# Causal attention maxima and scores on PE row tiles of 64, diagonal blocks masked four at a time, and a routing chain moved ahead of its tables

## The chip, the cores and the metric

One core of one Trainium2 chip. The metric is the device time of the whole program in microseconds; lower is better. Below, PE is the matmul engine (PEld its weight loads), DVE, ACT and POOL the vector, scalar and GpSimd engines, SP the queue that issues the DMAs.

## The reference

Two blocks over `x` of shape (4, 1024, 128). Block 0 is linear attention and a dense mixture of experts, and the change doesn't touch it. Block 1 is an attention with 16 heads of 8 elements and four "future" positions per query, and then two Kronecker-factored expert layers with top-2 routing. What matters here:

```
attn = einsum('bhtd,bhsd->bhts', q, k) * hs ** -0.5        # causal: s <= t
full = [causal part of attn, four future logits of each query]
sm = softmax(full);  x = x + (sm_causal @ v + sm_future @ v_future) @ W_proj.T

def kmoe(x, W_router, A, B, scale, bias, ...):
    logits = x @ W_router.T
    vals, idx = top_k(logits, 2);  probs = softmax(vals)
    Y = einsum('nkoi,nij,nkpj->nkop', A[idx], xs, B[idx])
    return einsum('nkop,nk->nop', Y, probs) * scale + bias
```

## The kernel before

The program is a chain of stages with a barrier behind each; the stages touched are `attention` and the first call of `route` (tag "ru").

**Attention.** For each of 4 batches the 16 heads go in 4 groups of 4 heads, so there are 16 groups in all; T = 1024 is 8 tiles of 128. Queries and keys are split into three bf16 parts each, and six products of parts are stacked along the contraction: tile QS holds 6 x 8 = 48 rows of query parts, KS the key parts in the same order, one such stack per head, in partitions 0 to 47. KM = 96 rows are used for a maximum's matmul, rows 48 to 95 being zeros, and KA = 99 for a score's: rows 96 to 98 of QS carry minus the row's shift in three bf16 parts, and those of KS are ones.

*Pass 1, the maxima* (`maxima`, line 1157). For each query tile t, each half of the keys up to it and each head, one matmul writes up to 512 scores of 128 queries into one of two PSUM banks (4 and 5, in turn), and where the piece holds the diagonal block a second matmul (line 1161, identity by LATER) adds -1e30 above the diagonal. DVE reduces the bank to one number per query (line 1031). That is 48 units per group, and matmul u waits until reduction u - 2 is done (`max_taken`). Then DVE takes the larger of the halves and of the future logits (MX, SHIFT, MG), PE transposes MG, DVE splits the negated shift in three bf16 parts (NEGM), and SP writes these by three DMAs into rows 96 to 98 of QS (line 997).

*Pass 2, scores and values.* A group has 12 units of (key tile, half of the queries). Per unit PE makes the scores of the four heads in two pairs (line 1211, banks 0 to 3), ACT takes the exponential of each pair (line 1131), POOL masks the diagonal block (line 1094), and PE multiplies by the values (line 1186: four heads, each on 32 columns of the array, fp32, which leave 8 records). Sums of a half are copied by ACT, transposed by PE (line 1197) and kept.

*Their order on PE* is written out by hand. Pass 1 of the next group runs between the steps of pass 2 of this one:

```
PER_UNIT, LEAD = NM // NU, 14
ORDER = ("first scores", "maximum", "second scores", "maximum", "values", "maximum", "maximum")
```

"values" are those of the unit before. LEAD says that 14 maxima of the next group are done before a group begins. Groups 0 to 15 form a loop over batches with the last batch outside it. Before the loop, all maxima of group 0 and 14 of group 1 run alone; in the last group no maxima are left.

*Loads.* SP reads the part stacks with 12 DMAs per group (six rows of QS, six of KS, line 991), each of 8 partitions x 4 heads x 1024. The first load waits for the zeros and ones that DVE, ACT and POOL write (lines 1021, 1104, 1072); the stage's first maximum waits for the load.

**Routing** (`route`, line 1627 on). In the first call DVE first clears LOW and makes the rest parts of the expert tables (`split.subtract_first`, line 1619, behind ACT's `round_off`, which waits for the tables' DMA), and only then takes the logits: top 2, differences, indices, one-hots, weights (lines 1679 to 1710). ACT's one exponential of that chain (line 1724) stands behind `round_off` and its half of the copy into XT (line 1722). POOL makes `subtract_second` (line 1624) and the other half of that copy (line 1670). PE then transposes the one-hots (lines 1737, 1739), and DVE copies them out (lines 1714, 1715).

Of the kernel before, what the change touches and what calls it, by code (L numbers as in the profile page):

```python
# [23 lines left out]
P = 128  # L24
# [668 lines left out]
GH = 4  # L693
# [7 lines left out]
KM = 96  # L701
# [244 lines left out]
MAX_UNITS = [(t, half, h) for t in range(NC) for half in range(t // HB + 1) for h in range(GH)]  # L946


def attention(nc, m, c, scratch):
# [5 lines left out]
    set_dve, set_act, set_pool, v_laid = (m.sem("at_" + n) for n in ("set_dve", "set_act", "set_pool", "v_laid"))  # L955
# [7 lines left out]
    LOADS = 2 * NT  # L963
# [15 lines left out]
    with nc.Block() as block:  # L979

        @block.sync
        def _(sp):
            def load(b, g):

                sp.wait_ge(score_mm, (b * NG + g + 1) * (2 * NU))
                for tile, qk, rows in ((c.QS, 0, ROW_Q), (c.KS, 1, ROW_K)):
                    for r, part in enumerate(rows):
                        src = scratch.qk[GH * g * HS:GH * (g + 1) * HS,
                                         bass.ds(b + (part * 2 + qk) * B, 1), :].rearrange(
                            "(h d) o t -> d h (o t)", d=HS)  # L990
# [21 lines left out]
            sp.wait_ge(set_act, 2 * NG - 1)  # L1012
            sp.wait_ge(set_pool, NG)
# [3 lines left out]
            sp.wait_ge(shift_rows, 16 * NS * B * NG)  # L1017

        @block.vector
        def _(dve):  # L1020
            nc.vector.memset(c.QS[:, 0, :, :], 0.0).then_inc(set_dve, 1)
# [3 lines left out]
            def reduce(b, g, units):  # L1025

                for u in units:
                    t, half, h = MAX_UNITS[u]
                    w = min(512, (t + 1) * P - 512 * half)
                    dve.wait_ge(max_mm, (b * NG + g) * NM + u + 1)  # L1030
                    nc.vector.reduce_max(c.MP[:, t, half, h:h + 1], c.PS[:, 4 + u % 2, 0:w], X_AXIS  # L1031
                                         ).then_inc(max_taken, 1)

            def group(b, g, last_one):
# [6 lines left out]
                for dst in (C4(c.SHIFT, b)[:, :, GH * g:GH * g + GH], c.MG[:, :, :].rearrange("p h n -> p n h")):  # L1041
                    last = nc.vector.tensor_tensor(dst, c.MX[:, :, :], C4(c.FMAX, b)[:, :, GH * g:GH * g + GH],
# [1168 lines left out]
```

## Time and profile before

| | us |
|---|---|
| median of 3 runs | 2072.68 (2071.99 to 2081.3) |
| profiled execution, own time | 2070.88 |
| its span, first to last instruction | 2069.2 |
| attention, first instruction to last group's end | 839.4 to 1482 |
| of it: maxima alone | 854.3 to 892.8 |
| one steady group | 34.88 |
| first routing | 1673.3 to 1720.2 |

Times are of one profiled execution, in us from the span's start. A busy share is an average over stages with different limits; a row of a timeline gives start, duration, engine, line, operation, output and inputs, and in brackets how long the engine sat idle before and what released it. Matmuls overlap: the distance from start to start is what one costs, not its duration.

### The profile page before, as it was taken

The page shows a single profiled execution, that of the slowest core. Times are in us where ns is not written, and L with a number is a line of the kernel's source. Part 1 is how long each engine was busy: PE and PEld are TensorE (multiplying, and loading weights), DVE is VectorE, ACT ScalarE, POOL GpSimd, SP SyncE. Part 2 cuts the span into 40 slices and gives each one's busy share as a digit, 9 for nine tenths or more (in the row PEclk, how much of TensorE's full clock was granted, in tenths as well). Part 3 has the DMA queues.
Part 4 walks back from the last instruction along what each step waited for, and adds up shares of the span by engine and source line. Part 5 has one row for each costly group of instructions (what it writes and reads, how often), then busy time and mean ns, then how long its engine had stood idle before and what let it go on. Part 6 is the DMA issues. An engine that isn't in the chain of part 4 may idle for free. (4 is left out here: it accounts for less than half of the span.)

```text
span 2069.2 us, 43971 instructions
## 1 busy us (share of the span) xinstructions
PE 1563.8 (76%) x16440; PEld 908.9 (44%) x16440; DVE 1209.2 (58%) x2820; ACT 774.0 (37%) x1080; POOL 398.6 (19%) x669
## 2 busy tenths in 40 slices
PE   5665589999999577589889889979566625768775
PEld 3333356666665233133333333323155514665675
DVE  3677645555555588577667667767289645231441
ACT  2111122222222244546445546555533243343341
POOL 1455400000000233312112112211223321001100
PEclk8777789999999899689899999999877758999888
DMA  4000000000000133311111111100122270104011
GB/s 132 0 0 0 0 1 0 0 0 0 0 0 0 54 121 122 81 25 25 17 22 28 17 24 26 22 13 1 58 76 76 58 160 3 44 4 83 2 20 29
DMA packets 90537, 69.68 MB, mean 34 GB/s; under 512 B 49792, under 2 KB 72192, under 8 KB 89728
## 3 DMA queue, kind: packets, MB, share of 16 engines
q1 hardware_dynamic: 89552, 66.75, 13.5%
q8 instruction: 117, 1.92, 0.4%
q10 hardware_dynamic: 816, 0.59, 0.1%
q14 instruction: 52, 0.43, 0.1%
HBM read 43.79 MB, written 23.13 MB: 32 GB/s over the span
## 5 line engine op out<-in xcount | busy, mean ns | idle before, releaser
L1031 DVE TENSOR_REDUCE MP<-PS 128x1 f32<-128x512 f32 (+3 forms) x768 | 394.1, 552 | 175.1 <-PE PS L1161 119.9
L1131 ACT ACTIVATE PT<-PS 128x1024 f32<-128x1024 f32 (+3 forms) x384 | 297.4, 812 | 197.4 <-PE PS L1211 196.5
L1157 PE MATMUL PS<-KS,QS 96*128 96x512 bf16 (+3 forms) x768 | 252.8, 354 | 67.8 <-DVE MP L1031 36.2
L1211 PE MATMUL PS<-QS,KS 99*128 99x512 bf16 (+3 forms) x768 | 193.6, 336 | 22.0 <-ACT PT L1131 13.6
L1157 PEld LDWEIGHTS PS<-KS,QS 96*128 96x128 bf16 x768 | 72.8, 99 | 301.2 <-DVE MP L1031 245.9
L1094 POOL TENSOR_SCALAR_AFFINE_SELECT PT<-PT 128x256 f32<-128x256 f32 x256 | 104.5, 409 | 508.2 <-ACT PT L1131 506.6
L582 DVE TENSOR_TENSOR HH<-PS,SG 128x1024 f32<-128x1024 f32 x72 | 88.2, 1224 | 145.7 <-PE PS L676 134.8
L1186 PE MATMUL PS<-PT,VG 128*32 128x512 f32 (+3 forms) x1536 | 168.3, 511 | 2.3 <-POOL PT L1094 1.3
L630 ACT ACTIVATE SG<-PS 128x1024 f32<-128x1024 f32 x72 | 72.9, 1023 | 253.9 <-PE PS L670 253.9
L659 PEld LDWEIGHTS PS<-WD,HH 128*128 128x128 f32 x1152 | 138.7, 192 | 30.6 <-issue 30.6
L676 PE MATMUL PS<-HT,WU 128*128 128x512 f32 x288 | 136.7, 597 | 11.0 <-DVE HH L582 11.0
L659 PE MATMUL PS<-WD,HH 128*128 128x128 f32 x1152 | 138.9, 275 | 0.0
L670 PE MATMUL PS<-HT,WG 128*128 128x512 f32 x288 | 137.9, 602 | 0.0
L1161 PE MATMUL PS<-LATER,IDENTB 128*128 128x128 bf16 x512 | 115.3, 233 | 0.0
L227 POOL TENSOR_TENSOR VE<-MV,EPS 128x2 f32<-128x2 f32 x80 | 15.6, 195 | 437.8 <-DVE MV L219 437.2
L1941 ACT COPY AG<-PS 128x512 f32<-128x512 f32 x64 | 68.2, 1202 | 69.4 <-PE PS L1771 41.3
L1211 PEld LDWEIGHTS PS<-QS,KS 99*128 99x128 bf16 x768 | 66.4, 100 | 60.5 <-ACT PT L1131 26.6
L574 DVE SCALAR_TENSOR_TENSOR Y<-PS,CW,Y 128x128 f32<-128x128 f32 x256 | 72.1, 344 | 32.7 <-PE PS L659 32.7
L676 PEld LDWEIGHTS PS<-HT,WU 128*128 128x128 f32 x288 | 54.6, 191 | 83.2 <-issue 66.0
L245 PE MATMUL PS<-IDENT,O 128*128 128x128 f32 x96 | 20.4, 322 | 87.2 <-DVE O L365 57.6
L1882 DVE TENSOR_TENSOR BG<-PS,WGT 128x512 f32<-128x512 f32 x64 | 68.7, 1209 | 17.8 <-PE PS L1771 15.9
L245 PE MATMUL PS<-IDENT,XN 128*128 128x128 f32 x96 | 25.3, 388 | 65.9 <-DVE XN L237 65.9
(263 smaller groups left out, 2676.3 us busy)
## 6 DMA issues: line engine op xcount, KB each, us to landing
future_v<-VF SPq DMA_DIRECT2D x8, 1024.0 KB, 4.2
VF<-future_v SPq DMA_DIRECT2D x8, 1024.0 KB
qk_parts<-PARTS SPq DMA_DIRECT2D x24, 256.0 KB, 2.6
QS<-qk_parts SPq DMA_DIRECT2D x96, 64.0 KB
KS<-qk_parts SPq DMA_DIRECT2D x96, 64.0 KB
HD<-ht_mid SPq DMA_DIRECT2D x8, 512.0 KB, 19.2
h<-H SPq DMA_DIRECT2D x8, 256.0 KB, 2.4
H<-h SPq DMA_DIRECT2D x8, 256.0 KB
```

Source lines behind the costliest of these rows:

```text
L582: nc.vector.tensor_tensor(c.HH[:, e % 2, :, :], c.PS[:, 4:6, :], c.SG[:, e % 2, :, :], ALU.mult).then_inc(mul_done, 1)
L630: nc.scalar.activation(c.SG[:, e % 2, :, :], c.PS[:, k:k + 2, :], ACT.Silu).then_inc(silu_done, 1)
L659: last = nc.tensor.matmul(c.PS[:, OUT_BANK[e], b * P:(b + 1) * P], c.HH[:, e % 2, k, b * P:(b + 1) * P], c.WD[:, e, k, :], start=(k == 0), ...
L670: last = nc.tensor.matmul(c.PS[:, 2 * (e % 2) + k, :], c.WG[:, e, k * P:(k + 1) * P], HT, start=True, stop=True)
L676: last = nc.tensor.matmul(c.PS[:, 4 + k, :], c.WU[:, e, k * P:(k + 1) * P], HT, start=True, stop=True)
L1031: nc.vector.reduce_max(c.MP[:, t, half, h:h + 1], c.PS[:, 4 + u % 2, 0:w], X_AXIS).then_inc(max_taken, 1)
L1094: nc.gpsimd.affine_select(out=diagonal, in_=diagonal, compare_op=ALU.is_ge, fill=0.0, base=0, pattern=[[0, 2], [1, P]], channel_multiplier ...
L1131: nc.scalar.activation(c.PT[:, u % 2, p, :, 0:w], c.PS[:, 2 * p:2 * p + 2, 0:w], ACT.Exp).then_inc(exp_done, 1)
L1157: last = nc.tensor.matmul(c.PS[:, 4 + u % 2, 0:w], c.QS[0:KM, slot, h, t * P:(t + 1) * P], c.KS[0:KM, slot, h, 512 * half:512 * half + w], ...
L1161: last = nc.tensor.matmul(c.PS[:, 4 + u % 2, w - P:w], c.IDENTB[:, :], c.LATER[:, :], start=False, stop=True)
L1186: last = nc.tensor.matmul(c.PS[32 * h:32 * h + 32, 6, o:o + w], c.VG[:, g % 2, s, h, :], c.PT[:, u % 2, h // 2, h % 2, 0:w], start=(s == 0 ...
L1211: mm = nc.tensor.matmul(c.PS[:, h, 0:w], c.KS[0:KA, g, h, s * P:(s + 1) * P], c.QS[0:KA, g, h, first:first + w], start=True, stop=True)
```

## The change

Two heads share a tile of QS and KS: even heads in partitions 0 to 63, odd heads in 64 to 127. Each head has its 48 rows and right behind them the three shift rows (KM = 48, KA = 51), with no zeros between. Its matmuls so use 64 rows of the array, at row 0 or row 64. QS and KS have half the size. Ones for rows 48 to 50 are written by two DVE memsets of 32 partitions each (32 to 63 and 96 to 127), and SP's first load waits for both; the loads and the shift rows are cut in two, one DMA for the even and one for the odd heads, so 24 and 6 per group.

The 48 units of maxima become 40 off-diagonal ones, with one matmul and no mask, and 8 diagonal ones at the group's end: four matmuls of 128 x 128, one for each query tile of a half against its own key tile, and one matmul of the identity by LATER4 (LATER four times side by side, 512 columns) on all 128 rows. DVE reduces such a bank to four numbers. MP has a third plane for them, and MX is one reduction over three planes.

In the first routing, DVE clears LOW and makes the rest parts after the one-hots are weighed, and ACT takes the exponential first.

```diff
-KM = 96
+KM = NT * HS
 KA = KM + NS
...
-MAX_UNITS = [(t, half, h) for t in range(NC) for half in range(t // HB + 1) for h in range(GH)]
+MAX_UNITS = [(t, half, h) for t in range(1, NC) for half in range((t - 1) // HB + 1) for h in range(GH)]
+MAX_UNITS += [(None, half, h) for half in range(HALVES) for h in range(GH)]
+
+def head_rows(tile, h, g, n):
+
+    z = 64 * (h % 2)
+    return tile[z:z + n, g, h // 2, :]
...
                         src = scratch.qk[GH * g * HS:GH * (g + 1) * HS,
                                          bass.ds(b + (part * 2 + qk) * B, 1), :].rearrange(
-                            "(h d) o t -> d h (o t)", d=HS)
-                        sp.dma_start(tile[r * HS:(r + 1) * HS, g, :, :], src).then_inc(qk_loaded[g], 16)
+                            "(j e d) o t -> e d j (o t)", d=HS, e=2)
+                        for e in range(2):
+                            z = 64 * e + r * HS
+                            sp.dma_start(tile[z:z + HS, g, :, :], src[e]).then_inc(qk_loaded[g], 16)
...
                 for n in range(NS):
-                    dst = c.QS[KM + n:KM + n + 1, g, :, :].rearrange("o h t -> o (h t)")
-                    sp.dma_start(dst, c.NEGM[:, g % 2, n, :]).then_inc(shift_rows, 16)
+                    for e in range(2):
+                        z, rows = 64 * e + KM + n, NC * GH // 2
+                        dst = c.QS[z:z + 1, g, :, :].rearrange("o j t -> o (j t)")
+                        sp.dma_start(dst, c.NEGM[rows * e:rows * (e + 1), g % 2, n, :]).then_inc(shift_rows, 16)
...
+            sp.wait_ge(set_dve, 2)
             for g in range(NG - 1):
-                sp.wait_ge(set_dve, 1)
-                sp.wait_ge(set_act, 2 * g + 1)
-                sp.wait_ge(set_pool, g + 1)
                 load(0, g)
...
-            nc.vector.memset(c.QS[:, 0, :, :], 0.0).then_inc(set_dve, 1)
+            for e in range(2):
+                nc.vector.memset(c.KS[64 * e + 32:64 * e + 64, :, :, :], 1.0).then_inc(set_dve, 1)
+            nc.vector.tensor_copy(c.LATER4[:, :, :], bcast(c.LATER[:, :].unsqueeze(1), [P, HB, P])
+                                  ).then_inc(set_dve, 1)
...
-                nc.vector.tensor_tensor(c.MX[:, :, :], c.MP[:, :, 0, :], c.MP[:, :, 1, :], ALU.max
-                                        ).then_inc(top_done, 1)
+                nc.vector.reduce_max(c.MX[:, :, :], c.MP[:, :, :, :].rearrange("p k n h -> p n h k"), X_AXIS
+                                     ).then_inc(top_done, 1)
...
-            for g in range(NG):
-                nc.gpsimd.memset(c.KS[0:KM, g, :, :], 0.0).then_inc(set_pool, 1)
...
-                    diagonal = half == t // HB
-                    last = nc.tensor.matmul(c.PS[:, 4 + u % 2, 0:w], c.QS[0:KM, slot, h, t * P:(t + 1) * P],
-                                            c.KS[0:KM, slot, h, 512 * half:512 * half + w],
-                                            start=True, stop=not diagonal)
-                    if diagonal:
-                        last = nc.tensor.matmul(c.PS[:, 4 + u % 2, w - P:w], c.IDENTB[:, :], c.LATER[:, :],
+                    q, k = head_rows(c.QS, h, slot, KM), head_rows(c.KS, h, slot, KM)
+                    if t is None:
+                        for n in range(HB):
+                            at_ = slice((HB * half + n) * P, (HB * half + n + 1) * P)
+                            nc.tensor.matmul(c.PS[:, 4 + u % 2, n * P:(n + 1) * P], q[:, at_], k[:, at_],
+                                             start=(n == 0), stop=False)
+                        last = nc.tensor.matmul(c.PS[:, 4 + u % 2, :], c.IDENTB[:, :],
+                                                c.LATER4[:, :, :].rearrange("p n k -> p (n k)"),
                                                 start=False, stop=True)
+                    else:
+                        w = min(512, t * P - 512 * half)
+                        last = nc.tensor.matmul(c.PS[:, 4 + u % 2, 0:w], q[:, t * P:(t + 1) * P],
+                                                k[:, 512 * half:512 * half + w], start=True, stop=True)
...
             if first:
-                nc.vector.memset(c.LOW[E1:P, :, :], 0.0)
-                split.subtract_first(dve)
                 dve.wait_ge(set_up, 1)
...
             last.then_inc(s["weighed"], 1)
+            if first:
+                nc.vector.memset(c.LOW[E1:P, :, :], 0.0)
+                split.subtract_first(dve)
...
+            act.wait_ge(s["diff"], 1)
+            nc.scalar.activation(c.PR[:, :, 1:2], c.PR[:, :, 1:2], ACT.Exp).then_inc(s["exp"], 1)
             if first:
                 split.round_off(act)
                 act.wait_ge(xt_loaded[0], 16 * 4)
                 nc.scalar.copy(c.XT[:, 0, :, :].rearrange("p n (k f) -> p f n k", f=4), XL[:, 0, :, :, :])
-            act.wait_ge(s["diff"], 1)
-            nc.scalar.activation(c.PR[:, :, 1:2], c.PR[:, :, 1:2], ACT.Exp).then_inc(s["exp"], 1)
```

How instructions stand on PE between the values of two units near a group's end (before: line 1157 a maximum's matmul, 1161 its mask, 1211 scores, 1186 values):

```order
371 L1186 MATMUL PS<-PT,VG 32x512 x4
372 L1155 REGISTER_ALU
373 L1157 MATMUL PS<-KS,QS 128x512
374 L1161 MATMUL PS<-LATER,IDENTB 128x128
375 L1155 REGISTER_ALU
376 L1157 MATMUL PS<-KS,QS 128x512
377 L1161 MATMUL PS<-LATER,IDENTB 128x128
378 L1208 ISA
379 L1211 MATMUL PS<-QS,KS 128x512 x2
```

The same place in the changed kernel (1165 the four diagonal blocks, 1167 their mask, 1222 scores, 1197 values):

```order
296 L1197 MATMUL PS<-PT,VG 32x512 x4
297 L1160 REGISTER_ALU
298 L1165 MATMUL PS<-KS,QS 128x128 x4
299 L1167 MATMUL PS<-LATER,IDENTB 128x512
300 L1160 REGISTER_ALU
301 L1165 MATMUL PS<-KS,QS 128x128 x4
302 L1167 MATMUL PS<-LATER,IDENTB 128x512
303 L1219 ISA
304 L1222 MATMUL PS<-QS,KS 128x512 x2
```

All eight last units of a group stand so; in the 40 others line 1161 is gone and nothing stands in its place. On DVE, the first routing's chain in the changed kernel:

```order
L1690 COPY LG<-PS 128x256
L1694 MAX TOP<-LG 128x8 x4
L1697 TENSOR_TENSOR PR<-TOP 128x4
L1700 MAX_INDEX TIX<-TOP,LG 128x8 x4
L1703 CAST TIF<-TIX 128x8
...
L1721 TENSOR_TENSOR BG<-BG,PR 128x256 x2
L1725 MEMSET LOW 64x2048
L1632 TENSOR_TENSOR BG<-BG,TWO 128x2048 x2
```

The last two rows, the memset and the tables' subtractions, stood ahead of the first of these rows.

## Rows read from the trace of the kernel before

**Rows 1.** The page's busy times: us (share of the span) x instructions
```profile
PE 1563.8 (76%) x16440; PEld 908.9 (44%) x16440; DVE 1209.2 (58%) x2820; ACT 774.0 (37%) x1080; POOL 398.6 (19%) x669
```
**Rows 2.** Stretches: length, busy of PE, PEld, DVE, ACT, POOL; clock, DMA share, GB/s
```profile
854.30:892.80 38.50, 31.61 (x109) 8.33 (x109) 31.19 (x69) 10.41 (x3) 1.67 (x6) 0.50 0.25 45
1086.49:1121.37 34.88, 31.80 (x236) 12.66 (x233) 26.40 (x56) 20.40 (x34) 7.21 (x20) 1.00 0.14 24
1456.75:1481.10 24.35, 20.67 (x150) 5.67 (x147) 0.00 (x0) 19.18 (x33) 6.41 (x16) 1.00 0.00 1
...
1730.00:1760.00 30.00, 17.34 (x1043) 14.98 (x1031) 12.42 (x12) 14.54 (x13) 0.00 (x0) 1.00 0.02 4
```
**Rows 3.** Timeline of PE in a steady group: start, us
```profile
1100.33 1.06 PE L1186 MATMUL PS<-PT,VG 128*32 128x512 f32 x8
...
1101.79 0.61 PE L1197 MATMUL PS<-IDENT,OF 128*128 128x128 f32 x4
1102.23 0.60 PE L1211 MATMUL PS<-QS,KS 99*128 99x512 bf16 x2
...
1103.64 1.06 PE L1186 MATMUL PS<-PT,VG 128*32 128x512 f32 x8
1104.64 0.61 PE L1157 MATMUL PS<-KS,QS 96*128 96x512 bf16 x2
1105.08 0.60 PE L1211 MATMUL PS<-QS,KS 99*128 99x512 bf16 x2
1105.81 0.39 PE L1157 MATMUL PS<-KS,QS 96*128 96x512 bf16 x1
1106.04 0.60 PE L1211 MATMUL PS<-QS,KS 99*128 99x512 bf16 x2
1106.47 0.38 PE L1157 MATMUL PS<-KS,QS 96*128 96x512 bf16 x1
1106.79 1.06 PE L1186 MATMUL PS<-PT,VG 128*32 128x512 f32 x8
...
1110.10 1.06 PE L1186 MATMUL PS<-PT,VG 128*32 128x512 f32 x8
```
**Rows 4.** Timeline of DVE, the same cycle
```profile
1105.07 2.52 DVE L1031 TENSOR_REDUCE MP<-PS 128x1 f32<-128x512 f32 x4 [0.76 <-PE PS L1157]
```
**Rows 5.** Line 2024 from 1900 to 1910: durations ns min/median/max, starts, forms
```profile
L2024 PE MATMUL PS<-HD,XT x75: 747/758/763, 1899.3 to 1909.7; 64*64 64x256 f32 x75
```
**Rows 6.** Groups of instructions by form: busy us, mean ns, idle before
```profile
L805 DVE TENSOR_REDUCE FUT<-FP 128x512 f32 x28 | 17.3, 678 | 1.0
```
**Rows 7.** Timeline of attention's start, DVE, SP and PE
```profile
839.89 1.76 DVE L1021 MEMSET QS<- 128x2048 uint32 x1 [2.26 <-PEq L72]
...
843.08 2.04 SPq L991 DMA_DIRECT2D QS<-qk_parts  x6
...
854.17 0.29 PE L1157 MATMUL PS<-KS,QS 96*128 96x128 bf16 x1 [21.03 <-DMA KS<-qk_parts]
```
**Rows 8.** Timeline of PE, the last eight maxima of group 0 begin and are past
```profile
877.81 1.21 PE L1157 MATMUL PS<-KS,QS 96*128 96x512 bf16 x2
...
883.68 0.27 PE L1157 MATMUL PS<-KS,QS 96*128 96x128 bf16 x1 [0.27 <-DVE MP L1031]
```
**Rows 9.** Timeline of the first routing
```profile
1705.43 7.43 POOL L1670 COPY XT<-HD 128x4096 f32<-128x4096 f32 x1 [5.46 <-DMA HD<-ht_mid]
...
1706.52 6.37 DVE L1701 TENSOR_SCALAR PR<-PR 128x4 f32<-128x4 f32 x1 [5.05 <-ACT PR L1724]
...
1719.01 1.21 DVE L1715 COPY OHTW<-PS 64x1024 f32<-64x1024 f32 x1
```
**Rows 10.** Line 997, the shift rows' DMAs: issue ns min/median/max, landing
```profile
L997 SPq DMA_DIRECT2D QS<-NEGM x48: 503/584/817, 887.1 to 1453.3; - x48
...
DMA to landing us min/median/max: 1.7/1.8/3.4
```

More of the change, by code:

```diff
@@ L1028, in reduce @@
                     t, half, h = MAX_UNITS[u]
[L1029 removed]
                     dve.wait_ge(max_mm, (b * NG + g) * NM + u + 1)
[L1031 to L1032 removed]
+                    if t is None:
+                        dst = c.MP[:, HALVES, HB * half:HB * half + HB, h]
+                        src = c.PS[:, 4 + u % 2, :].rearrange("p (n k) -> p n k", n=HB)
+                    else:
+                        dst, src = c.MP[:, half, t, h:h + 1], c.PS[:, 4 + u % 2, 0:min(512, t * P - 512 * half)]
+                    nc.vector.reduce_max(dst, src, X_AXIS).then_inc(max_taken, 1)
             def group(b, g, last_one):
@@ L1037, in group @@
                 dve.wait_ge(max_taken, (b * NG + g + 1) * NM + 2)
-                nc.vector.tensor_tensor(c.MX[:, :, :], c.MP[:, :, 0, :], c.MP[:, :, 1, :], ALU.max
-                                        ).then_inc(top_done, 1)
+                nc.vector.reduce_max(c.MX[:, :, :], c.MP[:, :, :, :].rearrange("p k n h -> p n h k"), X_AXIS
+                                     ).then_inc(top_done, 1)
                 dve.wait_ge(top_done, done(b, NG, g))
-                for dst in (C4(c.SHIFT, b)[:, :, GH * g:GH * g + GH], c.MG[:, :, :].rearrange("p h n -> p n h")):
-                    last = nc.vector.tensor_tensor(dst, c.MX[:, :, :], C4(c.FMAX, b)[:, :, GH * g:GH * g + GH],
-                                                   ALU.max)
-                last.then_inc(shift_done, 1)
+                future = C4(c.FMAX, b)[:, :, GH * g:GH * g + GH]
+                nc.vector.tensor_tensor(c.MG[:, :, :, :].rearrange("p e j n -> p n j e"),
+                                        c.MX[:, :, :].rearrange("p n (j e) -> p n j e", e=2),
+                                        future.rearrange("p n (j e) -> p n j e", e=2), ALU.max).then_inc(shift_done, 1)
+                nc.vector.tensor_tensor(C4(c.SHIFT, b)[:, :, GH * g:GH * g + GH], c.MX[:, :, :], future, ALU.max)
                 dve.wait_ge(shift_t, done(b, NG, g))
@@ L1099, in _ @@
         def _(act):
-            for g in range(NG):
-                if g:
-                    nc.scalar.copy(c.QS[:, g, :, :], bcast(c.ZERO[:, 0:1].unsqueeze(2), [P, GH, T])
-                                   ).then_inc(set_act, 1)
-                nc.scalar.copy(c.KS[KM:P, g, :, :], bcast(c.ONES[KM:P, 0:1].unsqueeze(2), [P - KM, GH, T])
-                               ).then_inc(set_act, 1)
             credit(act, [exp_done, exp_done, of_out, nd_out])
@@ L1210, in scores @@
                             h = 2 * p + k
-                            mm = nc.tensor.matmul(c.PS[:, h, 0:w], c.KS[0:KA, g, h, s * P:(s + 1) * P],
-                                                  c.QS[0:KA, g, h, first:first + w], start=True, stop=True)
+                            mm = nc.tensor.matmul(c.PS[:, h, 0:w], head_rows(c.KS, h, g, KA)[:, s * P:(s + 1) * P],
+                                                  head_rows(c.QS, h, g, KA)[:, first:first + w],
+                                                  start=True, stop=True)
                         mm.then_inc(score_mm, 1)
-                    pe.wait_ge(shift_rows, (b * NG + g + 1) * (16 * NS))
+                    pe.wait_ge(shift_rows, (b * NG + g + 1) * (32 * NS))
                     for u in range(NU):
```

25 lines of the change are left out of this document (13 added, 12 removed).

## The prediction

> **What bounds the kernel now.** I read in this order: the engines' busy shares, to see that no engine fills the span [rows 1]; the table of stretches, which shows the stages that the change touches [rows 2]; then PE and DVE in order of time inside one group of heads, because only there can be seen which wait ends last. A group of four heads takes 34.88 us at the full granted clock (1.00, that is 2.4 GHz), with PE busy 31.8 and DVE 26.4 of it: PE is the fuller one, but not alone.
>
> Below, V is the product with the values, S a pair of score matmuls, M a maximum's matmul, L the mask's matmul (LATER), D a diagonal unit of the change. A group has twelve V, and from V to V it goes in cycles of two S and four M. In the cycle from 1103.64 to 1106.79 [rows 3] PE does V (1.00 until the next start), two M (0.22 each), S (0.43), then waits until 1105.81 for a bank. DVE began the first reduction at 1105.07, does one in 0.61 [rows 4], and PE sees its bank free 0.74 after its start. The second bank so comes free at 1105.68 + 0.74 = 1106.42, and PE, slowed by the second S, is there at 1106.47. **PE and DVE set this cycle together**: whatever shortens S here gains 0.05 us at most. Only cycles in which PE never waits, as the one from 1100.33 to 1103.64, give back what is taken from PE.
>
> **The change, part by part.**
>
> *Work counts.* Per group DVE reduces the same widths in the same order: units of 512 stand again where they stood, and the eight last are now D, with four outputs of 128. A reduction of 512 with 64 outputs takes 0.68 [rows 6], so I price four outputs at nothing; its bounds are -0.02 and +0.1. On PE the bf16 columns are the same as well: 32 L of 128 go (28 of them from the 40 units that stay off D), and each of the eight D has four products of 128 and one L of 512. The gain is not in work but in overlap.
>
> *Overlap.* The two S of a pair stand in rows 0 to 63 and 64 to 127 and write different banks. That tiles overlap is seen in the 64x64 tiles of line 2024: 75 records of 256 fp32 columns in 10 us [rows 5]. The four fp32 transposes of 128 columns at 1101.79 take 0.44, 0.11 each [rows 3], twice what 128 bf16 columns take at 0.22 for 512. So 75 records of 256 need 75 x 0.21 = 16 us one after another. So a pair of S of 512 should take 0.22 instead of 0.43, and two M behind a V, which have unlike rows, 0.22 instead of 0.44.
>
> *Switches.* D puts an L of 128 rows between tiles of 64. A switch of tile shape is priced by V: from M's start to V's is 1106.79 - 1106.47 = 0.32, of which 0.22 is M's pitch [rows 3], so 0.10. V to M is 1.00; V's 8 records of 512 fp32 columns at twice the bf16 pitch, four tiles abreast, take 8 x 0.43 / 4 = 0.86, so 0.14 with the four staggered starts. I take **0.10 a switch**, the bounds are 0 and 0.17 (all that a matmul lasts beyond its pitch: 0.39 - 0.22).
> The Trainium skill (TensorEngine Tiling (Array Packing), Key Properties) says that changing the tiling mode drains the engine, and so speaks against putting L between tiles. The row shows 0.10 and not the whole 0.17; a drain to the end would be rival 3.
>
> *Cycles of a steady group.* D lasts 4 x 0.06 (128 bf16 columns, half of 0.11) + 0.10 + 0.22 + 0.10 = 0.66 on PE, where M stood with 0.22 or M and L with 0.28. Two cycles hold four D each: 1.00 + 4 x 0.66 + 2 x 0.22 - 0.05 = 4.03, PE alone; before they took 3.15 (1103.64 to 1106.79) and 3.31 (to 1110.10). **That is +0.88 and +0.72.** The cycle at 1100.33, where PE never waits, loses two S halves (-0.44), four L (-0.24), one M (-0.16) and gains two switches around its transposes (+0.2): -0.64. In the nine others PE has 2.2 (S) + 1.4 (24 L) + 1.1 (M abreast) = 4.7 less to stream, but most of it only lengthens waits for DVE. Walking each from the reduction's start as above, the two with 512-wide units at the end give 0.05, the one whose last M are 256 wide beside S of 512 gives 0.4, the group's first 0.25, the other five 0.1 to 0.3: -1.65. **Sum: +1.60 - 0.64 - 1.65 = -0.7 us a group.** 15 groups carry maxima of a later one: -10.0. With switches at 0 the two D cycles are held by DVE at about 3.6 and a group gains 1.6; at 0.17 its 17 switches cost 1.2 more and it loses 0.5.
>
> *Last group.* No maxima; PE 20.7 and ACT 19.2 of 24.4 us [rows 2]. Six cycles of 512 columns with PE a bit ahead of ACT give 0.2 each: -1.2 (0 to -2.5).
>
> *Start of attention.* Before, the first load left at 843.08, 3.2 us after DVE's start, and the first M ran at 854.17 [rows 7], 11.1 later. Now SP waits for two memsets on DVE of 4096 words each. One of 2048 words takes 1.76 [rows 7], so 7.0 for both from 839.89: the load leaves at 847.0. It is 24 transfers instead of 12 with the same bytes; I take the same 11.1 (bounds 8 and 15). M starts at 858.1: **+4.0** (+1 to +8). The memsets of KS on POOL and the copies on ACT that fall away were beside this path.
>
> *First stretch* (all maxima of group 0 and 14 of group 1, clock 0.50 throughout [rows 2]). The last eight units took 883.68 - 877.81 = 5.9 [rows 8]. As D at 1.2 GHz they take 8 x (0.43 + 0.43 + 2 x 0.13) = 9.0. The 54 others lose L, about 0.11 of a pair's ping-pong with DVE in 21 pairs: -2.3. **+0.8.**
>
> *Shift rows.* SP issues 6 transfers of 0.58 instead of 3, the last lands 1.8 later [rows 10]: 5.3 us after the numbers are ready, against some 7 us until the next group's scores. Queued behind them are the loads (24 now, some 10 us), needed a group later. Costed at 0; the cover left is 1.5 us, and where a landing takes its longest (3.4) the scores wait.
> *MX* reduces 96 numbers instead of comparing 32 (+0.1), but MG is written first (-0.1): 0.
>
> *Routing chain.* Before, DVE's chain stood behind the tables' DMA and subtractions, and two of its small steps waited behind POOL: line 1701 lasts 6.37 and ends with POOL's copy [rows 9]. Now it runs at 1674 to 1681, when DVE and POOL have nothing, and memset and subtractions follow while the tables are still on their way. What ends last then is POOL's copy of XT, at 1705.43 + 7.43 = 1712.86, since its transfer lands at 1705.4 as before; the stage ended at 1719.01 + 1.21 = 1720.22. **-7.4** (-5 to -8).
>
> **The sum**: -7.4 + 4.0 + 0.8 - 10.0 - 1.2 = -13.8, against the profiled execution's own 2070.88 (span 2069.2): 2057.1, so **2057**. The median of the three runs is 1.8 above that execution; I leave it out. A difference under 0.5%, 10.4 us, can't be told from none here.
>
> **The rivals.**
> 1. *Switches hide* behind weight loads: 15 groups gain 1.6, not 0.7: 2043. For it: the idle of V's switch may be V's own fp32 weights. Against: 0.10 stands at every V. Chance 0.13.
> 2. *The group stays where it is*: D's cycles or late shift rows eat the gain, routing alone is left: 2057 + 10 = 2067. For it: 1.5 us of cover, and 4.03 counts no wait. Chance 0.15.
> 3. *The drain is whole*, 0.17 a switch: 15 x 1.2 = 18 more, 2075. Against: V's rows. Chance 0.06.
> 4. *Slower: the two row tiles don't overlap* (same PSUM partitions, other bank). Then S keeps 0.43 and M stays serial: D cycles +0.43 each, the one at 1100.33 +0.6, the others about 1.0 together, +2.5 a group, last group +1.2: 2057 + 38.7 = 2096. It decides from 1.6 us a group on. For it: the tiles seen in rows 5 differ in columns too. Against: no row shows such a limit, and 16 us of streaming in 10 is not far from what two column halves alone would give, so the rows leave it open. Chance 0.07.
> The Trainium skill (TensorE: Matmul & The Clock Gate, Part 3) measures 3.07 times for four row tiles abreast, which speaks against this rival; no run shown here has that case.
> 5. *Slower: the clock falls.* The first stretch stayed at 0.50 with PE busy 31.6 of 38.5 us; the loop's PE now streams less. PE streams some 20 us a group after the change at 2.4 GHz; at 1.2 GHz that is 40 and its switches 5, some 46 us a group by this estimate, and five such groups give 2117. Against: 1730 to 1760 keeps 1.00 with PE busy 17.3 of 30 [rows 2]. Chance 0.05.
>
> **How the numbers follow.** The forecast's case has 0.54, and reaches by its bounds from 2048 to 2066; about 0.08 of it lies above 2060.5, where faster by 0.5% ends. Faster: 0.46 + 0.13 = 0.59, rounded to 0.60. Same: 0.08 + 0.15 + 0.06 = 0.29, given as 0.28. Slower: 0.12. The range goes down to rival 1 with its start bound, 2038, and up to rival 3 with the start's +4, 2079; rivals 4 and 5 and the tails lie outside.
>
> **What would show it.** Right: S of a pair start within 0.01 us of each other; a steady group of 34.2 us at clock 1.00; two V-to-V cycles near 4.0, the one with the transposes near 2.7; first M at about 858; PE's transposes in routing at about 1681 less the shift of the stages before, and the stage ended by POOL. Wrong: D's L starting 0.06 after its last 128 columns (rival 1); S pairs 0.43 long (4); a clock under 0.9 inside the loop (5); scores of a new group waiting for the DMA of QS (2).

## The result, and the profile after

The changed kernel takes 2131.4 us (median of 4 runs, 2121.49 to 2135.96) against 2073.6 for the kernel before: ratio 1.027, with a 95% interval of 1.0239 to 1.0301. It is **slower by 2.7%**, where 2057 was forecast and faster held 0.60 of the chance. The profiled execution has a span of 2129.6 us, 60.4 over the one of before. Here and below a median is of all executions and a ratio only of those in the faster of the two states that a kernel can run in; of experiment 3 two of four, the profiled one among them, were in the slower state, the profiled one 0.4% above a fast one.

The page's busy times (as [rows 1]) and the row of the granted clock, in 40 slices of the span:

```profile
PE 1594.5 (75%) x16409; PEld 882.3 (41%) x16440; DVE 1214.2 (57%) x2822; ACT 751.6 (35%) x1073; POOL 384.2 (18%) x665
...
PEclk8777799999998998566678786697868866999887
```

The busy times hardly moved. The clock row, a digit for 53 us, has mostly 6 to 8 all through attention (slices 17 to 29), where the kernel before kept 1.00 in a steady group [rows 2]. The table of stretches shows it closer. A group's **mark** is here the DVE copy that begins its shift row (`parts[:, 0, :]`, line 1068 of the changed kernel); there are 16. The first row is of the kernel before and goes from its first mark to its last; the second is the same of the changed kernel, the others go through two of its groups; columns as in [rows 2].

```profile
885.96:1450.89 564.93, 492.92 (x3451) 191.21 (x3455) 396.69 (x839) 307.61 (x504) 105.66 (x290) 0.95 0.12 20
...
899.92:1514.84 614.92, 524.53 (x3423) 161.83 (x3457) 400.49 (x840) 310.06 (x504) 105.11 (x290) 0.74 0.07 19
926.97:944.04 17.07, 14.74 (x124) 5.63 (x128) 12.75 (x31) 9.70 (x16) 2.84 (x7) 1.00 0.01 3
944.04:967.93 23.89, 21.55 (x113) 5.43 (x106) 14.06 (x28) 10.97 (x18) 4.36 (x13) 0.50 0.12 35
967.93:985.00 17.07, 14.78 (x124) 5.65 (x128) 12.75 (x32) 9.66 (x16) 2.84 (x7) 1.00 0.01 2
985.00:1008.89 23.89, 21.55 (x113) 5.42 (x107) 14.05 (x28) 11.06 (x18) 4.36 (x13) 0.50 0.12 35
```

Before, the same 15 groups took 564.93 us at a mean clock of 0.95, and a steady group kept 1.00 throughout [rows 2]. Now six of the 15 groups take about 40.96 (40.87 to 41.05), of which 17.07 at 2.4 GHz and 23.89 at 1.2 GHz; the others take 37.5 to 47.4, and none is at full clock throughout. Between the marks PE stands at 1.2 GHz for 313.8 us by the clock's records, against 61.5 before; the mean in a row tells the same, since 2 x (1 - 0.74) x 614.92 = 320. PE does not stand idle for long before the clock falls: from 926.97 to 1008.89, with two stretches at either level, its longest gap is 0.70 us. The 50.0 us that the 15 groups lost are five sixths of the 60.4.

**Where the clock is full, the change does what was forecast.** The two cycles with diagonal units as a stretch, at clock 1.00, and PE in them in order of time:

```profile
1101.58:1109.63 8.05, 7.55 (x64) 3.26 (x64) 5.67 (x9) 5.27 (x10) 0.03 (x1) 1.00 0.00 1
...
1101.58 1.07 PE L1197 MATMUL PS<-PT,VG 128*32 128x512 f32 x8
...
1103.87 0.39 PE L1222 MATMUL PS<-QS,KS 51*128 51x512 bf16 x2
1104.10 0.39 PE L1165 MATMUL PS<-KS,QS 48*128 48x128 bf16 x4
1104.42 0.39 PE L1167 MATMUL PS<-LATER,IDENTB 128*128 128x512 bf16 x1
1104.74 0.39 PE L1222 MATMUL PS<-QS,KS 51*128 51x512 bf16 x2
...
1105.61 1.06 PE L1197 MATMUL PS<-PT,VG 128*32 128x512 f32 x8
...
1109.63 1.06 PE L1197 MATMUL PS<-PT,VG 128*32 128x512 f32 x8 [0.25 <-ACT PT L1137]
```

The two scores of a pair start 0.003 us apart, and the pair is past in 0.23 (1103.87 to 1104.10), D in 0.64 (to 1104.74, forecast 0.66), and the two cycles take 4.03 and 4.02 (forecast 4.03). DVE's reductions with four outputs take what the others of 512 do, as its groups by form from 900 to 1520 show:

```profile
L1045 DVE TENSOR_REDUCE MP<-PS 128x1 f32<-128x512 f32 x240 | 154.1, 686 | 82.7 <-PE PS L1172 78.1
L1045 DVE TENSOR_REDUCE MP<-PS 128x4 f32<-128x512 f32 x120 | 81.8, 693 | 38.3 <-PE PS L1167 24.7 <-remote 13.6
```

The stage's start in order of time, as in [rows 7]:

```profile
841.14 6.88 DVE L1029 MEMSET KS<- 32x8192 bf16 x1 [3.52 <-issue]
...
849.79 6.88 DVE L1029 MEMSET KS<- 32x8192 bf16 x1 [1.76 <-issue]
...
856.70 4.08 SPq L1000 DMA_DIRECT2D QS<-qk_parts  x12
...
866.55 0.29 PE L1172 MATMUL PS<-KS,QS 48*128 48x128 bf16 x2 [33.43 <-DMA KS<-qk_parts]
```

The first maximum runs at 866.55 and not at 858.1. And the end of the first routing [rows 9]:

```profile
1736.46 0.69 DVE L1550 COPY LT<-PS 128x512 f32<-128x512 f32 x1 [9.76 <-PE PS L1588]
...
1740.44 0.21 ACT L1734 ACTIVATE PR<-PR 128x4 f32<-128x4 f32 x1 [1.24 <-DVE PR L1697]
...
1762.41 7.44 ACT L1738 COPY XT<-HD 128x4096 f32<-128x4096 f32 x1
1769.76 7.43 POOL L1683 COPY XT<-HD 128x4096 f32<-128x4096 f32 x1 [4.90 <-DMA HD<-ht_mid]
```

POOL ends the stage, 40.7 us after DVE's copy of the logits' operand at 1736.46; before, DVE ended it at 1720.22, 48.6 after this copy:

```profile
1671.64 0.69 DVE L1537 COPY LT<-PS 128x512 f32<-128x512 f32 x1 [9.76 <-PE PS L1575]
```

The 60.4 us divide so: start +12.4, first maximum to first mark +1.6, the 15 groups +50.0, last mark to last V +0.6, routing -7.9, the stages between and behind +3.7, of which 3.5 stand behind the routing, where the program is the same; no run here says why.

### The profile page after: what moved, and what is told of

Its sections match the earlier page's. It is cut to its first block and busy times, and to the rows that moved or that the text cites. A ratio compares the mean times of both kernels' runs of the same rounds, so it can differ in the third digit from the quotient of the medians.

```text
span 2129.6 us, 44402 instructions
## 1 busy us (share of the span) xinstructions
PE 1594.5 (75%) x16409; PEld 882.3 (41%) x16440; DVE 1214.2 (57%) x2822; ACT 751.6 (35%) x1073; POOL 384.2 (18%) x665
## 5 line engine op out<-in xcount | busy, mean ns | idle before, releaser
L1045 DVE TENSOR_REDUCE MP<-PS 128x1 f32<-128x512 f32 (+4 forms) x768 | 398.4, 553 | 221.4 <-PE PS L1172 162.3
L1172 PE MATMUL PS<-KS,QS 48*128 48x512 bf16 (+3 forms) x640 | 215.9, 421 | 99.2 <-DVE MP L1045 63.2
L1197 PE MATMUL PS<-PT,VG 128*32 128x512 f32 (+3 forms) x1536 | 209.1, 625 | 6.8 <-ACT PT L1137 3.3
L1172 PEld LDWEIGHTS PS<-KS,QS 48*128 48x128 bf16 x640 | 53.5, 99 | 337.0 <-DVE MP L1045 240.1
L1222 PE MATMUL PS<-QS,KS 51*128 51x512 bf16 (+3 forms) x768 | 179.4, 409 | 14.2 <-ACT PT L1137 7.2
L1902 DVE SCALAR_TENSOR_TENSOR HD<-PS,SCL,BUP 128x2048 f32<-128x2048 f32 x8 | 18.8, 2351 | 86.7 <-PE PS L1827 86.7
L670 PEld LDWEIGHTS PS<-HT,WG 128*128 128x128 f32 x288 | 50.4, 193 | 38.8 <-issue 38.8
```

Source lines behind the costliest of these rows:

```text
L670: last = nc.tensor.matmul(c.PS[:, 2 * (e % 2) + k, :], c.WG[:, e, k * P:(k + 1) * P], HT, start=True, stop=True)
L1045: nc.vector.reduce_max(dst, src, X_AXIS).then_inc(max_taken, 1)
L1172: last = nc.tensor.matmul(c.PS[:, 4 + u % 2, 0:w], q[:, t * P:(t + 1) * P], k[:, 512 * half:512 * half + w], start=True, stop=True)
L1197: last = nc.tensor.matmul(c.PS[32 * h:32 * h + 32, 6, o:o + w], c.VG[:, g % 2, s, h, :], c.PT[:, u % 2, h // 2, h % 2, 0:w], start=(s == 0 ...
L1222: mm = nc.tensor.matmul(c.PS[:, h, 0:w], head_rows(c.KS, h, g, KA)[:, s * P:(s + 1) * P], head_rows(c.QS, h, g, KA)[:, first:first + w], s ...
```

## The experiments

Every loss of the groups was to be traced to the clock or to something else. Theory W at first: score pairs and maxima run abreast, PE is sooner done and waits for DVE, and the clock falls for that. Its rival R: matmuls of 48 and 51 rows do less than those of 96 and 99, and the clock falls for that. D: the switches of tile that the diagonal units bring are what brings it down. From experiment 5 on comes T: it is the size of the tile, 64 rows or 128, and not how many of them are used.

**1. One tile.** The change with all four heads in rows 0 to 50, so that nothing overlaps (the loads and the shift rows, not shown below, are again one DMA each for all four heads):

```diff
 def head_rows(tile, h, g, n):
-    z = 64 * (h % 2)
-    return tile[z:z + n, g, h // 2, :]
+    return tile[0:n, g, h, :]
```

> The change, but all four heads of a group in rows 0 to 50, so every score and maximum still uses 64 rows and D still switches, while no two of them can overlap. Theory W (PE streams abreast, so it is done sooner and stands waiting for DVE; the clock falls after such stretches): the granted clock stays at 1.00 through whole groups as in the kernel before, a steady group takes 35.5 to 37.5 us (D's +1.6 and two S of full length per D cycle), and the run 2090 to 2115, faster than the changed kernel. Theory R (the clock falls because matmuls of 48 or 51 rows are less work than those of 96 or 99): clock in the loop 0.70 to 0.80 as in the changed kernel, groups of 41 us or more, run over 2131. Theory D (the switches of D bring it down): clock falls behind each group's two D cycles, run 2115 to 2150.

2422.2 us, ratio 1.1597 [1.1551, 1.1643]. The stretch between the marks, and 40 us in it:

```profile
897.42:1793.85 896.43, 840.80 (x3449) 253.48 (x3449) 410.62 (x839) 318.98 (x504) 105.13 (x290) 0.52 0.08 13
1020.00:1060.00 40.00, 39.51 (x158) 12.16 (x158) 17.93 (x32) 14.57 (x22) 3.25 (x8) 0.50 0.03 6
```

**W fell at once.** PE is busy 39.51 of 40 us, and its clock stays at 0.50. Taking the overlap away cost another 290 us: overlap does not bring the clock down, if anything it helps against that. D alone can't explain the further loss either, as the switches are those of the change. But R had the clock at 0.70 to 0.80 and the stretch shows 0.52, so no theory had the size.

**2. Maxima twice.** The changed kernel, each off-diagonal maximum's matmul issued twice into its bank:

```diff
-                        last = nc.tensor.matmul(c.PS[:, 4 + u % 2, 0:w], ..., start=True, stop=True)
+                        for _ in range(2):
+                            last = nc.tensor.matmul(c.PS[:, 4 + u % 2, 0:w], ..., start=True, stop=True)
```

> The changed kernel with each of the 40 off-diagonal maxima's matmuls issued twice into the same bank (the second overwrites the first). W: the second fills time in which PE waited, the clock stays at 1.00 for far longer, steady groups of 35 to 37 us at full clock, and the run gets faster than the changed kernel in spite of the added work: 2075 to 2110. R: the rows per matmul are unchanged, so the clock stays at 0.70 to 0.80 and 40 x 0.21 to 0.43 us a group are added: 2180 or more. D: as R, since the switches are all still there.

2180.1 us, ratio 1.0496 [1.0467, 1.0525], as R and D expected of the time, where W had 2075 to 2110. But 246.3 us stand at 1.2 GHz against 313.8, so added work of few rows does hold the clock somewhat; a group at full clock takes 36.9, and that costs more than is won. It speaks against W once more and doesn't separate R from D.

**3. Maxima of 48 rows in the kernel before.** The other 48 rows are zeros, so nothing changes in the numbers:

```diff
-                    last = nc.tensor.matmul(c.PS[:, 4 + u % 2, 0:w], c.QS[0:KM, slot, h, t * P:(t + 1) * P],
-                                            c.KS[0:KM, slot, h, 512 * half:512 * half + w],
+                    last = nc.tensor.matmul(c.PS[:, 4 + u % 2, 0:w], c.QS[0:NT * HS, slot, h, t * P:(t + 1) * P],
+                                            c.KS[0:NT * HS, slot, h, 512 * half:512 * half + w],
```

> The kernel before with one edit: a maximum's matmul contracts over 48 rows and not 96 (the other 48 are zeros, the result is the same). Nothing overlaps, since S and V and L keep 128 rows; M becomes a 64-row tile. W: PE's stream is as long as before or longer by the switches, the clock stays at 1.00, group 34.9 to 40 by switches of up to 0.10, run 2073 to 2140 by the switches alone. R: the clock falls in the loop to 0.8 or less, run over 2110. The clock row decides, not the time.

2418.4 us (four runs, 2381.2 to 2471.5), ratio 1.1547 [1.1482, 1.1612]:

```profile
888.05:1796.11 908.06, 862.28 (x3447) 219.37 (x3447) 415.63 (x839) 320.06 (x504) 106.14 (x290) 0.57 0.08 13
1020.00:1060.00 40.00, 38.68 (x152) 9.81 (x153) 17.88 (x34) 13.36 (x22) 5.58 (x16) 0.50 0.12 21
```

The kernel before, with no tile abreast of another and no diagonal unit, loses 15% by one edit that leaves out products with zeros. Of the 908 us, 781.8 are at 1.2 GHz. The edit also puts switches between its maxima and all else, so it doesn't tell rows from switches: experiments 13 and 14 do that in part.

**4. Routing alone**, the edits of the change in `route` on the kernel before.

> The kernel before with only the first routing reordered. The stage from LT's copy to the end of POOL's copy of XT takes 40.7 us in the changed kernel against 48.6 before, so all theories expect 2065.7 here, 7.9 under the kernel before (ratio 0.996), with the granted clock of attention as before.

2070.0 us against 2077.3, ratio 0.9971 [0.9954, 0.9988], by its interval 2.5 to 9.6 us faster. In its profile the stage ends 40.8 after the copy, 7.8 less than before. The expectation held.

**5 to 8.** Which rows, and what the zeros are worth. 5 and 6 change KM in the kernel before to 65 and 125 (KS is then set to ones over all rows, which the zeros of QS cancel). 7 adds 13 rows of zeros to the changed kernel. 8 puts the diagonal units alone into the kernel before, on 96 rows.

```diff
-KM = NT * HS
+KM = 64 - NS
...
+            for e in range(2):
+                nc.gpsimd.memset(c.QS[64 * e + 32:64 * e + 64, :, :, :], 0.0).then_inc(set_pool, 1)
```

> The kernel before with KM = 65 in place of 96: a maximum's matmul takes 65 rows and a score's 68, all of them still on tiles of 128 rows, so no tile switches are added and no stream gets shorter; the results are the same. Theory R (what holds the clock is rows in use times columns): M and S together use 133 rows where they used 195 and where the third experiment, at 2418 us, used 147; the clock falls to 0.50 to 0.70 in the loop and the run takes 2300 to 2450. Theory T (it is the size of the tile, 64 against 128 rows) and theory D (it is the switches of tile): clock 1.00 in the groups as before, 2070 to 2080.

> The kernel before with KM = 125: 29 more rows of zeros in every maximum and score, no column and no instruction more. R: the clock holds where it now falls, at the loop's three turns and perhaps in the maxima alone at the start; the turns cost some 3 x 3 us by the clock and the first stretch up to 10, so the run takes 2055 to 2070 (ratio 0.990 to 0.998). T and D: 2073, ratio 1.000. The ones of KS are now written by POOL over all rows, which may move the first load by up to 8 us: the first maximum's start is to be read apart.

> The changed kernel with KM = 61: 13 rows of zeros ahead of the shift rows, so maxima use 61 and scores 64 rows of the same 64-row tiles, with the same overlap, switches and columns. R: 125 rows for M and S together instead of 99, so the clock falls later or not at all; groups of 34.5 to 38 us instead of 41, run 2060 to 2110. T and D: as the changed kernel, 2125 to 2140.

> The kernel before with the change's diagonal units alone: 96 and 99 rows, one head behind the other, no tile of 64 rows, no zeros removed. R: rows times columns are as before, so the clock stays at 1.00; D takes 4 x 0.06 + 0.22 = 0.45 on PE where M took 0.22, so the two D cycles grow by 0.7 to 0.9 each and the others give little; group 35.0 to 36.5, run 2073 to 2100. D: no switches are added, the same. A fall of the clock here would speak against R and D both.

Between the marks of experiment 5, with 65 and 68 rows:

```profile
888.99:1465.73 576.74, 505.40 (x3451) 195.74 (x3455) 398.24 (x840) 308.40 (x504) 105.89 (x290) 0.92 0.11 20
```

Of experiment 6, with 125 and 128:

```profile
885.83:1444.82 558.99, 486.91 (x3451) 189.31 (x3455) 397.01 (x840) 307.54 (x504) 105.89 (x290) 0.96 0.12 21
```

Of experiment 7, the change with 61 and 64:

```profile
901.65:1468.47 566.82, 480.62 (x3453) 157.95 (x3457) 396.80 (x839) 307.67 (x504) 105.13 (x290) 0.87 0.08 20
```

Of experiment 8, the diagonal units alone:

```profile
888.24:1458.15 569.91, 496.17 (x3453) 191.58 (x3457) 397.22 (x839) 307.74 (x504) 105.96 (x290) 0.93 0.12 20
```

**7 is the experiment on the change itself**: 13 rows of zeros take it from 2131 to 2085.7 us (ratio to before 1.0046 [1.0028, 1.0064]), and the time at 1.2 GHz from 313.8 to 143.0. Instructions, tiles and switches on PE are the same (SP's first load waits for the zeros too, and the first maximum runs at 868.26, 1.7 later). T and D expected 2125 to 2140, so neither is enough alone. Its group at full clock also prices the rest of the forecast; one group as a stretch, the marks of two neighbours, and the values from the cycle with the transposes through the two with diagonal units:

```profile
936.25:970.40 34.15, 29.23 (x234) 10.43 (x234) 26.25 (x57) 20.41 (x34) 7.20 (x21) 1.00 0.10 25
...
936.25 0.46 DVE L1069 CAST NEGM<-SH 32x128 bf16<-32x128 f32 x1
...
970.40 0.46 DVE L1069 CAST NEGM<-SH 32x128 bf16<-32x128 f32 x1
...
957.13 1.07 PE L1201 MATMUL PS<-PT,VG 128*32 128x512 f32 x8
...
959.84 1.06 PE L1201 MATMUL PS<-PT,VG 128*32 128x512 f32 x8
...
963.87 1.07 PE L1201 MATMUL PS<-PT,VG 128*32 128x512 f32 x8
```

34.15, and 34.29 for the next: 34.2 was forecast. The cycle with the transposes takes 2.71 (forecast near 2.7), the next 4.03. Experiment 8 gives 2085.1 (1.0047 [1.0026, 1.0068]) with a group of 34.81 by its marks: diagonal units cost nothing at full clock when they need no switch. One of them on PE, and the scores behind it:

```profile
1078.36 0.40 PE L1165 MATMUL PS<-KS,QS 96*128 96x128 bf16 x4
1078.59 0.38 PE L1167 MATMUL PS<-LATER,IDENTB 128*128 128x512 bf16 x1
1078.81 0.60 PE L1222 MATMUL PS<-QS,KS 99*128 99x512 bf16 x2
```

It takes 0.45 (1078.36 to 1078.81) where it takes 0.64 in the change, so a switch is 0.10 (two in 0.19). Of the 8 us that the run lost, 5 are groups at the loop's turns, with 77.4 us at 1.2 GHz for 61.5; the rest is not accounted for.

Experiment 6 comes to 2074.9 us against 2077.1, ratio 0.9986 [0.9972, 0.9999], so by its interval at most 6 us faster, less than R expected (2055 to 2070); 41.2 us stand at 1.2 GHz in its profile, which is of the fastest of its 12 executions. Experiment 5, of two executions, did **not** do what R expected: 2098.2 (1.0104 [1.0078, 1.013]), 94.7 us at 1.2 GHz and not hundreds, though its 65 and 68 rows are fewer in sum than the 48 and 99 of experiment 3. R as "rows in sum" fell with that. T and D missed too: they had the clock at 1.00 and 2070 to 2080, and 94.7 us at 1.2 GHz are 33 more than before.

**9 to 12.** Can the change be saved? 9 spreads the eight diagonal units over the group:

```diff
-MAX_UNITS += [(None, half, h) for half in range(HALVES) for h in range(GH)]
+DIAGONAL = [(None, half, h) for half in range(HALVES) for h in range(GH)]
+MAX_UNITS = [u for i, d in enumerate(DIAGONAL) for u in MAX_UNITS[5 * i:5 * i + 5] + [d]]
```

10 takes 7 and sets zeros and ones group by group:

```diff
-            for e in range(2):
-                nc.vector.memset(c.KS[64 * e + 32:64 * e + 64, :, :, :], 1.0).then_inc(set_dve, 1)
+            nc.vector.memset(c.KS[:, 0, :, :], 1.0).then_inc(set_dve, 1)
+            for g in range(NG):
+                nc.vector.memset(c.QS[:, g, :, :], 0.0).then_inc(set_dve, 1)
...
+            for g in range(1, NG):
+                nc.gpsimd.memset(c.KS[:, g, :, :], 1.0).then_inc(set_pool, 1)
```

11 is both, and 12 is the kernel before with 125 rows and the routing's edits.

> The changed kernel with the same 48 units per group in another order: a diagonal unit behind every five others, not all eight at the group's end. Work, rows, switches and widths are the same. Theory R2 (the clock falls in the stretches where PE, on 48 and 51 rows, waits for DVE's narrow chain, and rises in D's two cycles, whose masks are full): the D's now fill the stretches that were thin, so the half clock between the first and the last group's mark goes from 313.8 to under 200 us, and D's 0.66 lies partly beside waits for DVE, so a group at full clock takes 33.2 to 34.2 us instead of 34.3; run 2075 to 2110. Rival (rows alone decide, order does not matter): half clock 280 or more, run 2120 to 2140.

> The padded kernel of the seventh experiment (61 and 64 rows) with zeros and ones written group by group over all partitions, by DVE for group 0 and by DVE and POOL for the others, and each group's load waiting for its own. All theories: the first load leaves at about 843 instead of 858.4 and the first maximum runs 15 us earlier at 852.8, so the run takes 2068 to 2078, 13 to 16 under the seventh's 2085.7; the granted clock within the groups can shift by how it falls at the loop's turns, which may give or take 8.

> 61 and 64 rows, the early start and the spread diagonals together, on top of the change. R2: the clock holds inside the groups as in the kernel before (half clock 80 us or less between the marks), groups of 33.2 to 34.2 us, so 15 groups save some 12 us, the start 1.4, the routing 7.9 against the kernel before: 2045 to 2060, ratio 0.985 to 0.993. Rival (order does not matter): no better than the run beside it with the diagonals at the end, 2068 to 2078.

> The kernel before with 125 and 128 rows and the reordered routing: no tiles of 64, no D. The routing gives 7.9 and the rows 4.5 by the profiles (both measured alone), so 2062 to 2068, ratio 0.993 to 0.997. It is the rival of the kernel that has everything: if this is as fast, the tiles of 64 rows bring nothing even where the clock holds.

9: 2148.0 us, ratio 1.0368 [1.0333, 1.0403], 302.5 us at 1.2 GHz and a group of 34.36 at full clock. Theory R2's expectation failed in both parts: order brings nothing, neither for the clock nor for what D costs. The rival was right on the clock, but the run is 17 us over the change's 2131.4, where it had 2120 to 2140. 10: 2072.2 us, ratio 0.9992 [0.9969, 1.0015], 13.5 under experiment 7, as expected. (Its profile is of the slowest of its ten executions, 2086.4 us with 184.3 at 1.2 GHz.) Its start in order of time:

```profile
840.24 1.76 DVE L1032 MEMSET KS<- 128x2048 bf16 x1 [2.26 <-PEq L72]
842.17 0.91 DVE L1034 MEMSET QS<- 128x1024 uint32 x1 [0.16 <-issue]
843.11 4.08 SPq L1000 DMA_DIRECT2D QS<-qk_parts  x12
...
852.98 0.29 PE L1180 MATMUL PS<-KS,QS 61*128 61x128 bf16 x2 [19.48 <-DMA KS<-qk_parts]
```

11: 2074.9 us, ratio 1.0001 [0.9978, 1.0023], no better than 10, so the rival held here too. Its 145.8 us at 1.2 GHz eat what its groups of 34.36 gain. 12: **2061.9 us, ratio 0.9937 [0.9913, 0.9962]**, the fastest of all kernels here, with the edits of experiments 4 and 6 together (whose ratios multiply to 0.9957); between its marks:

```profile
888.42:1446.16 557.74, 483.01 (x3406) 189.45 (x3455) 396.44 (x839) 307.44 (x504) 106.14 (x290) 0.96 0.12 21
```

**13 and 14.** Open was why 3 fares so much worse than 5. Both runs are experiment 3 with another number of rows in the maxima, the scores at 99: 64 rows keep the 64-row tile and its switches, 65 rows have neither. Their expectations call S the theory that the tiles or their switches bring the clock down, however many rows there are.

> The third experiment with 64 rows of a maximum's matmul and not 48: 16 rows of zeros more, the same tiles of 64 rows, the same switches against scores of 99 rows. Theory R (rows in use hold the clock): half clock between the marks well under the 782 us of the third experiment, 100 to 500, run 2160 to 2330. Rival S (the switches, or a 64-row tile between 128-row ones, bring the clock down, however many rows it has): 700 us or more, run 2390 to 2450.

> One row more, 65, so that the maximum's tile has 128 rows like all others: no switches are left. R: as the fifth experiment or a little better (scores keep 99 rows there 68), half clock 62 to 95 us, run 2073 to 2095. S: the same. The step from 64 to 65 rows against the step from 48 to 64 tells how the loss divides: R alone expects the larger step at 48 to 64, S alone the whole of it at 64 to 65.

Between the marks of experiment 13:

```profile
887.49:1656.18 768.69, 718.88 (x3451) 201.54 (x3455) 409.38 (x839) 315.11 (x504) 106.46 (x290) 0.73 0.09 15
```

And experiment 14:

```profile
889.28:1465.05 575.77, 505.14 (x3451) 195.57 (x3455) 397.88 (x839) 308.40 (x504) 106.12 (x290) 0.92 0.12 20
```

2276.1 us (ratio 1.0962 [1.0887, 1.1037]) and 2091.9 (1.0075 [1.0046, 1.0104]), two executions each. The runs of the family, by rows of a maximum (M) and of a score (S); the last three columns are of one profile each:

| rows of M / of S | tile of M | us | between the marks | of it at 1.2 GHz | group at full clock |
|---|---|---|---|---|---|
| 48 / 99 (exp. 3) | 64 | 2418.4 | 908.1 | 781.8 | 39.6 |
| 64 / 99 (exp. 13) | 64 | 2276.1 | 768.7 | 410.9 | 39.6 |
| 65 / 99 (exp. 14) | 128 | 2091.9 | 575.8 | 94.0 | 34.9 |
| 65 / 68 (exp. 5) | 128 | 2098.2 | 576.7 | 94.7 | 34.9 |
| 96 / 99 (before) | 128 | 2077.1 | 564.9 | 61.5 | 34.9 |
| 125 / 128 (exp. 6) | 128 | 2074.9 | 559.0 | 41.2 | 34.9 |

The loss divides in two: 371 us less at 1.2 GHz come from 16 rows of zeros on the same tiles, with the same group of 39.6 at full clock; 317 more go with the last row, which does away with the 64-row tile and with 71 switches in a group (97 against 26, counted in the trace, for 4.74 us at full clock). The first step is rough: by the mean granted clocks, 0.747 and 0.762 in experiment 3's runs of 2413.9 and 2381.2 us against 0.812 and 0.820, it is by an estimate 275 to 405 us over the whole program. R's numbers held in both runs, and S's failed in experiment 13. But rows alone hardly make the second step: one row goes with 317 us where the 31 rows from 65 to 96 go with 33. So rows tell on the same tiles, and tile and switches together tell beside them. Experiments 5 and 14 differ in the scores' rows, 68 and 99, and in what the added rows hold (ones in KS against the zeros of QS in 5, zeros in both in 14), and stand at 1.2 GHz for 94.7 and 94.0 us: with 65 rows in the maxima neither told anything.

## Why the prediction was wrong, step by step

*Overlap.* Right. A pair takes 0.23 for 0.22.

*Switches, 0.10 each.* Right: 0.19 for two by D in the change (0.64) and in experiment 8 (0.45). The drain that the Trainium skill names (TensorEngine Tiling (Array Packing), Key Properties) is there, and it is 0.10 in this case's rows, not a matmul's whole tail.

*Cycles of a steady group.* Right at full clock: 4.03 and 4.02 for 4.03, 2.71 for the cycle with the transposes, the group 34.15 to 34.29 for 34.2 (in experiment 7; the changed kernel has no group at full clock). The sum over them has a slip: 15 times -0.7 is -10.5 and not -10.0. So has the range, whose lower end comes to 2040 by its own terms and not 2038. Neither decides anything. *DVE's four outputs* at nothing: right, 0.693 for 0.686.

***Work counts*, with rival 5, is the step that failed.** It counted PE's work in columns and found it unchanged, and costed the zero rows' removal at nothing. Rows 48 to 95 of a maximum's matmul were zeros, but rows of zeros helped to hold the clock: 13 of them put back take 171 of the 314 us at 1.2 GHz away and 46 us off the run (experiment 7). In place of -10.0 the 15 groups measured +50.0. The argument against rival 5 rested on a busy share, 17.3 of 30 us at clock 1.00 in 1730 to 1760 [rows 2]; experiments 1 and 3 show PE busy 39.51 and 38.68 of 40 us at 0.50, so busy share is no measure of it, even as a comparison. The rival had the right effect with a chance of 0.05, and a wrong mechanism (PE "streams less" by overlap; experiment 1 is the test of that and refutes it) and size: five groups wholly at 1.2 GHz, 60 us, where in fact all 15 stood there for part of their time, 50 us. The Trainium skill (TensorE: Matmul & The Clock Gate, HAM oscillation — how this bites in real kernels) puts the loss of clock down to gaps in which PE idles; in those 40 us of experiments 1 and 3 no gap is longer than 0.71 us and PE still stays at 0.50, and in the changed kernel the clock falls at 944 with none longer than 0.70 us before it, so the rows here show another way to it.

*Last group*, -1.2 forecast, +0.6 measured from the last mark to the last V, with 6.8 us of it at 1.2 GHz.

*Start*, +4.0 forecast, +12.4 measured, outside the bounds of +1 to +8. The price was taken from a memset of zeros, whose row reads uint32, 2048 words in 1.76 [rows 7]. The new ones are bf16, 8192 elements each: 6.88, so an element costs what a word did. 3.5 were forecast for each, and the 1.76 between them was not seen, nor that DVE begins 1.25 later. The load took 9.9 from its first issue to the first maximum, where 11.1 was taken. Experiment 10, with one memset of 2048 elements and one of 1024 words ahead of the load, has its first maximum at 852.98, 13.6 sooner than the change.

*First stretch*, +0.8 forecast, +1.6 measured. *Shift rows* at nothing: PE's list of waits from 900 to 1520 has no transfer in it. *Routing*, -7.4 forecast: -7.9 in the changed kernel's profile, -7.8 in experiment 4's, ended by POOL as said.

So the sum failed on the clock, which had no term; beside it the start was off by 8.4 us and the last group by 1.8, the other terms stood within 1 us, and the 3.7 us between and behind the stages had none. Left over, though, is a question of worth: even with the clock mended as far as the 64 rows allow and the start repaired, the change comes to no difference (experiments 10 and 11), although some 8 us of routing are in it, while the routing edits with more zero rows, and no 64-row tile, give 0.6% (experiment 12). The 0.7 us a group that overlap brings at full clock are there, but 143.0 and 145.8 us at 1.2 GHz (experiments 7 and 11) against 61.5 take them back.

Not settled: why the clock follows the rows, and how rows and switches combine. Experiment 3 against 13 and the change against 7 show rows, 13 against 14 shows a tile's size, its switches and one row together, which weren't tried apart; the change has 43 switches in a group where the kernel before has 26, and how much of the 143 us that experiment 7 still stands at 1.2 GHz is theirs, no run tells. Why 99 or 68 rows of the scores made no difference is open too.

## What to carry to other kernels

Before zeros are removed from a contraction, or heads packed on fewer rows, ask what they do for PE's clock: here 13 rows of them were worth 46 us in one layout and 16 rows about 121 in another (ratios 1.1547 and 1.0962). Test it cheaply, by cutting or adding rows of zeros in the old kernel and reading the granted clock alone, before the layout is rebuilt. A duration is carried over from a row only with its element type: a memset of bf16 ones is priced by elements, one of zeros by words.

## What was not expected of the hardware

- PE at 1.2 GHz for nearly all of 896 us (mean clock 0.52) while busy for 840.8 of them (experiment 1).
- More zero rows give clock back even where the kernel was thought steady, in the first group and at the loop's turns: 94.7 and 94.0 us at 1.2 GHz for 65 rows (experiments 5 and 14), 61.5 and 58.7 for 96 (before and experiment 4), 41.2 and 40.1 for 125 (experiments 6 and 12).
- In six of 15 groups the clock kept one pattern: 17.07 us at 2.4 and 23.89 at 1.2 GHz, 40.96 in all. In all 15 the full clock stood over the two cycles with diagonal units, whose masks use 128 rows and 512 columns; spread evenly over the group they held it no better (experiment 9).
